# Cross-attention and feed-forward: another order of the second queries, the second values and the first maxima scores on TensorE

### What does this kernel compute?

```python
x = x + xattn(layernorm(x), ctx)       # residual 1
x = x + ffn(layernorm(x))              # residual 2

def xattn(x, context):
    q, k, v = x @ w_q + b_q, context @ w_k + b_k, context @ w_v + b_v   # split in 16 heads
    weights = softmax(q k^T / sqrt(32))
    return (weights @ v) @ w_o + b_o

def ffn(x):
    real = x @ cos(theta + theta_noise)
    imag = x @ sin(phi + phi_noise)
    return sqrt(real * real + imag * imag)
```

### What was edited?

On TensorE the second half of the queries runs directly behind the first feed-forward product and ahead of the values of groups 2 and 3; the first round of scores for the maxima follows these values directly, ahead of the second feed-forward product. This round now waits for the high part of the queries (`q_hi`) in place of the rest part (`q_ready`). On ScalarE the high part of the second queries is taken ahead of the logs of groups 2 and 3. The second queries go to bank 1 in place of bank 4, and feed-forward products 0 and 1 to bank 0 in place of bank 1, with waits to match.

```diff
-Q_BANK = (0, 4)
+Q_BANK = (0, 1)
-FFN_BANK = (1, 1, 1, 0)
+FFN_BANK = (0, 0, 1, 0)
-V_BANK = (5, 6, 1, 2)
+V_BANK = (5, 6, 0, 2)
@@ ScalarE
                     square(0)
+                if q_tile.exists:
+                    query_hi(1)
                 if s.exists:
                     for g in (2, 3):
                         log_sums(g)
                         inverse_sums(g)
-                if q_tile.exists:
-                    query_hi(1)
@@ TensorE
                     wait(pe, xt2_ready, ffn, 2, 2)
+                    wait(pe, q_ready, q_tile, 2, 1)
                     feed_forward(0)
+                if q_tile.exists:
+                    queries(1)
                 if s.exists:
                     values(2)
                     values(3)
                 if q_tile.exists:
+                    if is_step(q_tile, 0):
+                        pe.wait_ge(v_ready, 2)
                     wait(pe, exp_done, s, HALVES * HG, HALVES * HG)
-                    queries(1)
+                    wait(pe, q_hi, q_tile, 2, 2)
+                    scores_for_max(0)
                 if is_step(s, FIRST + 1):
                     pe.wait_ge(wv_loaded, 16 * CT)
+                    pe.wait_ge(q_ready, 1)
                     v_product(2)
                 if ffn.exists:
                     if is_step(ffn, 0):
                         pe.wait_ge(trig_lo, ANGLE_TILES)
                     wait(pe, sq_done, ffn, 2 * SUB, 1)
                     feed_forward(1)
-                if q_tile.exists:
-                    if is_step(q_tile, 0):
-                        pe.wait_ge(v_ready, 2)
-                    wait(pe, exp_done, s, HALVES * HG, HALVES * HG)
-                    wait(pe, q_ready, q_tile, 2, 2)
-                    scores_for_max(0)
                 if is_step(s, FIRST + 1):
                     v_product(3)
                 if s.exists:
...
                     wait(pe, sq_done, ffn, 2 * SUB, 2)
+                    wait(pe, q_ready, q_tile, 2, 2)
                     feed_forward(2)
```

### Where does the old version spend its time?

How to read it: one execution, slowest core, us unless ns; L and a number is a source line. 1 busy time by engine, 2 the same in 40 slices (tenths; PEclk the granted TensorE clock), 3 DMA queues, 4 the chain that set the end, 5 groups by cost and what they waited for, 6 DMA issues and landing times.

```text
span 1141.2 us, 23553 instructions
## 1 busy us (share of the span) xinstructions
PE 1087.8 (95%) x9596; PEld 849.1 (74%) x9596; DVE 822.6 (72%) x1714; ACT 567.9 (50%) x1054; POOL 273.5 (24%) x303
## 2 busy tenths in 40 slices
PE   7656999999999999999999999999999999999987
PEld 3344777777887777778777777887777778877765
DVE  4874777777777777777877777778777777777652
ACT  4252355545544555454455555544555455445542
POOL 4365122211222221212222212222222112222011
PEclk9786999999999999999999999999999999999999
DMA  8111010011111100101101001111100111100001
GB/s 303 45 50 37 1 38 20 20 38 38 38 38 38 38 20 20 38 38 38 39 37 36 8 34 38 38 38 38 38 24 16 38 39 37 38 20 20 20 15 42
DMA packets 15532, 44.25 MB, mean 39 GB/s; under 512 B 2496, under 2 KB 3008, under 8 KB 15424
## 3 DMA queue, kind: packets, MB, share of 16 engines
q1 hardware_dynamic: 15424, 42.74, 10.3%
HBM read 25.96 MB, written 16.78 MB: 37 GB/s over the span
## 4 chain that ended last, share of the span: by engine, by line
PE 91%; POOL 4%; DVE 3%; ACT 1%; issue 1%; DMA 0%; POOLq 0%; ACTq 0%
PE bank L768 64%; PE bank L823 10%; PE bank L813 6%; PE bank L861 5%; PE bank L843 3%; PE bank L782 1%; POOL xres L367 1%; POOL xres L392 1%; PE bank L943 1%; POOL angle_part L365 1%; DMA probs<-in_ctx_dram 0%; DVE xres L576 0%; DVE sq_real L576 0%; POOL sq_real L367 0%; POOL xres L369 0%
## 5 line engine op out<-in xcount | busy, mean ns | idle before, releaser
L768 PEld LDWEIGHTS bank<-xt,wq 128*128 128x128 f32 x1536 | 187.7, 190 | 18.7 <-issue 14.6
L768 PE MATMUL bank<-xt,wq 128*128 128x256 f32 x1536 | 200.8, 287 | 0.4 <-DVE xt L652 0.4
L768 PE MATMUL bank<-wcos,xt 128*128 128x512 f32 x768 | 196.2, 404 | 2.4 <-DVE xt L652 1.7
L768 PE MATMUL bank<-wsin,xt 128*128 128x512 f32 x768 | 192.4, 399 | 0.7 <-ACT sq_real L478 0.7
L768 PE MATMUL bank<-wo,att_t 128*128 128x512 f32 x768 | 189.4, 402 | 0.8 <-DVE att_t L671 0.8
L478 ACT ACTIVATE sq_real<-bank 128x512 f32<-128x512 f32 x64 | 38.3, 598 | 290.0 <-PE bank L768 290.0
L635 DVE TENSOR_REDUCE rowmax<-bank 128x4 f32<-128x512 f32 x256 | 157.9, 679 | 26.1 <-PE bank L843 26.1
L768 PEld LDWEIGHTS bank<-wcos,xt 128*128 128x128 f32 x768 | 139.3, 188 | 47.4 <-issue 12.8
L768 PEld LDWEIGHTS bank<-wo,att_t 128*128 128x128 f32 x768 | 142.9, 189 | 36.0 <-DVE att_t L671 1.2
L768 PEld LDWEIGHTS bank<-wsin,xt 128*128 128x128 f32 x768 | 140.1, 188 | 31.1 <-ACT sq_real L478 1.1
L379 POOL TENSOR_TENSOR vareps<-meanvar,eps 128x2 f32<-128x2 f32 x64 | 12.8, 200 | 575.2 <-DVE meanvar L615 575.2
(11 more groups left out here) (100 smaller groups left out, 1360.4 us busy)
## 6 DMA issues: line engine op xcount, KB each, us to landing
xres<-in_x_dram SPq DMA_DIRECT2D x32, 512.0 KB, 3.5
out_dram<-xres SPq DMA_DIRECT2D x31, 512.0 KB, 2.6
probs<-in_L_xattn_w_q_dram SPq DMA_DIRECT2D x1, 1024.0 KB, 8.8
probs<-in_L_xattn_w_o_dram SPq DMA_DIRECT2D x1, 1024.0 KB, 11.4
probs<-in_ctx_dram SPq DMA_DIRECT2D x1, 768.0 KB, 4.5
v_sb<-in_L_xattn_w_k_dram SPq DMA_DIRECT2D x1, 768.0 KB, 6.1
sq_real<-in_L_ffn_theta_dram SPq DMA_DIRECT2D x2, 256.0 KB, 7.3
sq_real<-n_L_ffn_theta_noise_dram SPq DMA_DIRECT2D x2, 256.0 KB, 7.5
```

Source lines behind the costliest of these rows:

```text
L768: last = pe.matmul(out_, left(a, f), right(b, f), start=(f == 0 and n == 0), stop=(f == FT - 1 and n == 2))
```

### How fast was the old version?

| what | before |
|---|---|
| median of 3 runs | 1143.07 us (1141.14 to 1143.62) |
| profiled execution: time / span | 1142.99 / 1141.2 us |
| TensorE matmul busy | 1087.8 us (95%) |
| VectorE busy | 822.6 us (72%) |
| ScalarE busy | 567.9 us (50%) |
| GpSimd busy | 273.5 us (24%) |
| granted TensorE clock, mean | 0.98 |
| TensorE's share of the chain that ended last | 91% |

### Did it help?

New time over old: 1.0052, so slower.

The changed kernel took 1148.27 us (median of 5 runs, 1147.39 to 1148.79) against 1143.07 us: ratio 1.0052, 95% interval 1.0041 to 1.0064. It is slower, as forecast, but by 5.2 us and not by 20.

A forecast was written before the change was run, and what follows sets the result against it. TensorE is full in steady steps (busy 95% of the span), so a new wait in its stream costs time. The late att_t was taken as 0.65 us per step over 31 steps, about 20 us: 1163 us, range 1149 to 1178 us.

The forecast's parts named there:

- the slack and the mechanism: Chain from second values to att_t ends 1.48 us before the output projection needs it; queries put ahead delay it about 3.0 us.
- the chance of 0.89: Chance given to the changed kernel being slower, against 0.06 for faster and 0.05 for within 0.2%.
- the 0.65 us per step for the wait: Output projection on TensorE waits for a late att_t; 0.65 us taken per step over 31 steps, about 20 us.
- a first weight load: After a wait, a drained TensorE also shows some of its first weight load, 189 ns mean on the page.
- the gain of 0.1 us: One switch fewer per step on TensorE between full-array products and small head tiles, estimated to save about 0.1 us.
- the query rest work had slack: The query rest work, like first exponentials and bank reuse, has slack and should not bind; no size given.
- The other side of the forecast: Undisturbed VectorE chain ends just before the projection, so only the saved switch counts: 3 us, 1140 us; faster 0.06.

### Why the direction was right and the size wrong

**Main cause, shown.** The change puts 24 matmuls of the second queries ahead of the second values. The chain behind these values (logs on ScalarE, then VectorE up to att_t) starts 2.8 us later, and the output projection, left where it was, waits for it in every steady step. This wait costs 0.42 us a step, and the rest of the change saves 0.28. Cutting two VectorE operations per group out of the chain, for the two groups concerned, removed the wait and brought the changed kernel from 1148.27 to 1131.62 us and its step from 32.90 to 32.48 us. With the queries moved ahead, and the maxima scores left in their old place, the kernel took 1147.65 us: this move is enough for the whole loss.

**The balance per step.** The kernel before took 32.76 us. With the new banks and the new wait alone it took 32.65, so 0.11 were won there. With the chain cut short, so that nothing waits at the projection, the old order took 32.66 and the new one 32.48: the order gives 0.17 to 0.18, of which 0.07 lie between the first feed-forward product and the start of the projection (11.29 against 11.22 us) and 0.11 in the projection, which in the old order starts right behind the small head tiles, matmuls on 32 rows of the array (5.80 against 5.69). The wait costs 32.90 - 32.48 = 0.42. Net, -0.11 - 0.17 + 0.42 = +0.14 us a step.

**Right: the slack and the mechanism.** The prediction read that the chain ended 1.48 us before the projection and would be pushed back by about 3.0 us while the projection stayed. After the change the values start 616.58 - 610.76 = 5.82 us after the first feed-forward product, where they started 611.46 - 608.46 = 3.00 after it: 2.82 us later. This product in the kernel before:

```profile
608.46 3.07 PE L768 MATMUL bank<-wcos,xt 128*128 128x512 f32 x12
```

Without the wait, in the changed kernel with the shortened chain, the projection follows the values' start after 614.82 - 609.43 = 5.39 us; 8.40 - 3.0 = 5.4 were forecast. The direction itself was a closer thing than the chance of 0.89 says: it hung on 0.14 us a step, the difference of a loss of 0.42 and a saving of 0.28.

**Failed: the 0.65 us per step for the wait.** It measured 0.42. The prediction gave 1.5 us for a chain that stays as stretched as it was (one VectorE operation at 1.29 us where its twin took 0.41, and a cast at 0.59 that takes 0.28 alone), and 0.3 to 0.6 for one that loses the stretch; it added something for a first weight load, and took 0.65. The stretch went away whole: the chain fell from 6.92 to 5.67 us, and came 5.67 - 5.39 = 0.28 us too late. The stretch was GpSimd's addition of bo_row, which ran from 613.70 to 616.43 in the kernel before, over the VectorE operation that took 1.29 us; after the change it falls into VectorE's idle time and the operation takes 0.42. Held back into the chain again, in a kernel that took 1255.4 us, it stretched the same operation to 1.22 us. GpSimd's timeline could have told this before the prediction, though narrowly: the addition starts when the normalised rows are ready, which the change doesn't move, and ends at 616.43, while VectorE's part of the chain, 3.0 us later, would start at 613.54 + 3.0 = 616.54. At the other end it was narrower still: after the change GpSimd's next addition starts at 621.86, 0.04 us behind the chain's last operation (621.82), which keeps its 0.43 us; in the kernel with the additions held back the same operation took 1.37.

In this case's rows the operations that stood still read and write SBUF alone (rden from att and rden; the cast and the rest part of att_t), and those beside them that read a PSUM bank kept their 0.41 to 0.43 us. The Trainium skill bears on this in "SBUF — State Buffer", section "SBUF: two separate sides": VectorE and GpSimd share one pair of ports as an exclusive lock, taken for a whole instruction, which matters for VectorE operations with two SBUF inputs (against a GpSimd operation that reads SBUF) or in a two-port mode. The trace agrees, with 1.29 against 0.42 us for an operation with two SBUF inputs.

**Failed: the gain of 0.1 us.** It was 0.28 us a step (32.76 to 32.48), 0.17 from the order and 0.11 from a wait that the prediction didn't see. The sum that led to 1163 us, 31 x 0.65, didn't take even the 0.1 off; of the 0.51 us a step by which it was too high, 0.23 are the wait and 0.28 this saving. The prediction also held that the query rest work had slack. In the kernel before it had none: the first maxima scores waited for the rest part of the second queries, which they don't read; it ended at 619.16 and they started at 619.26. The trace shows hardly any idle time there: about 0.01 us on the matmuls in most steady steps, and on their weight load 0.42 us in place of 0.37 without the wait, which the trace books under "issue".

The Trainium skill, "TensorEngine Tiling (Array Packing)", section "Key Properties", says that a change of tiling mode drains TensorE. The runs agree so far that the new order, with three changes of tile form in place of four between the first feed-forward product and the projection, is 0.18 us a step faster; what a single change costs by itself was not measured. The values directly ahead of the scores are a change too, from 128x32 to 32x128: the last block of the values took 618.44 - 617.90 = 0.54 us of the stream there, as it did ahead of the full-array queries before, and 0.43 inside the run of values.

**The other side of the forecast** was a chain that, undisturbed, ends just ahead of the projection. It lost its stretch as that side had it, and still came 0.28 us too late (5.67 against 5.39). The loss was 0.42, so about 0.14 came on top of the lateness. The projection behind the wait took 5.80 us in place of 5.69; whether this is the drained TensorE and its weight load of which the prediction spoke was not tested.

### What carries over to other kernels?

Moving work ahead of a block delays everything that hangs on that block: count the chain from its start to its consumer, and compare it with what TensorE still has to do in between. Before using the durations of such a chain in its new place, see what the other engines ran beside it, since a stretch can belong to the neighbour and vanish, or come back, with the timing. A wait on more than is read (here the rest part, where only the high part was used) can cost time in a full stream without a row that names it; the distance between the starts of two blocks shows it.

### What was not expected of the hardware?

- A wait of 0.18 us shown on the matmuls ahead of the projection cost 0.42 us of the step. The weight loads show more of it (19.8 us over 31 waits, 0.64 each), and the projection itself took 5.80 instead of 5.69 us.
- When the wait grew to 2.84 us, with GpSimd's additions held in the chain, TensorE's granted clock was 1.00 up to it and 0.77 on average over the projection behind it; from 609.74 to 611.74 us it was 0.50, the lower of its two levels (1.2 of 2.4 GHz). The projection took 7.3 us, and the clock was back at 1.00 afterwards. This came in 21 of the 28 steps with a wait of 2.82 to 2.84 us. In the other 7, after the same wait, the clock stayed at 1.00 and the projection took 5.8 us; what sets the two kinds of step apart is open. The kernel's waits on TensorE for att_t came to 88.2 us, against 12.8 in the changed kernel. Of the 109.6 us by which the span of that kernel exceeded the changed one (1255.2 against 1145.6), these waits account for 88.2 - 12.8 = 75.4; most of the other 34 is this slower running, about 1.5 us in each of the 21 steps.
- In the same kernel two GpSimd additions of 2.7 us beside the chain lengthened it by 0.80 + 0.32 + 0.62 + 0.94 = 2.7 us.
